# Deep recommendation head: the first tower in step 3, quartered tower layers, paired dense seeds, no dummy matmuls

## The diff under test

`TOWER_STEPS` goes from (2, 8, 13) to (3, 8, 13), and the products of a tower step are split by `others` at 20, 26 and 31 for the first pair and at 12, 20 and 28 for the other two. Where one block-diagonal matmul per half batch did both lookups of a pair in a layer, each lookup now has its own matmul, on its own quarter of the array in layer 1 (64 rows, 64 columns) and with 64 rows and 32 columns in layer 2. The dense layers put the two halves of the batch on the two halves of the partitions: one ScalarE activation in place of two, and seeds that alternate between row halves. The upper seed rows are read by VectorE from PSUM in place of ScalarE writing them out. All `keep_warm` matmuls are gone, as are the zeroings of `w1` and `w2`; some small loads move to other queues, and the weights of steps 1 to 3 are asked for once those of step 0 have landed. Where round 3 begins, VectorE makes the tails before it spreads.

```diff
-    TOWER_STEPS = (2, 8, 13)
+    TOWER_STEPS = (3, 8, 13)
...
+            sp.wait_ge(early_w_loaded[1], 2 * 16)
             for s in range(1, W_RING):
                 load_weights(sp, s)
...
+            for side in range(2):
+                at = slice(E * side, E * side + E)
+                sp.dma_start(w1[at, :, :], sw1[1 + side:F:2].rearrange("f e h -> e f h")).then_inc(pairs_loaded, 16)
+                for h in range(NH):
+                    sp.dma_start(w2[at, h, :, :], sw2[1 + (side + h) % 2:F:2].rearrange("f h o -> h f o")
+                                 ).then_inc(pairs_loaded, 16)
...
+                pool.dma_start(bias_lane[:, 0:1], bass.AP(db2.tensor, 16, [[1, 16], [0, 8], [1, 1]])
+                               ).then_inc(bias_lane_loaded, 16)
+                pool.dma_start(bias_lane[:, 1:2], bass.AP(db2.tensor, 0, [[0, P // S_OUT], [1, S_OUT], [1, 1]])
+                               ).then_inc(bias_lane_loaded, 16)
...
-            for h in range(NH):
-                act.wait_ge(dense_layer1, h + 1)
-                nc.scalar.activation(hidden_d[:, cols(h)].rearrange("p (b n) -> p b n", b=2),
-                                     psum[0:E, 2 + 2 * h:4 + 2 * h, 0:2 * P], ACT.Relu, bias=bias1_d[:]
-                                     ).then_inc(hidden_d_ready, 1)
+            act.wait_ge(bias_d_loaded, 2 * 16)
+            act.wait_ge(dense_layer1, 4)
+            nc.scalar.activation(hidden_d[:].rearrange("p (b n) -> p b n", b=2), psum[:, 2:4, 0:2 * P], ACT.Relu,
+                                 bias=bias1_d[:]).then_inc(hidden_d_ready, 1)
...
-            def lane_rows(n, h, side, bank):
-                act.wait_ge(seed_done, n + 1)
-                nc.scalar.activation(rows[:, 0, side, cols(h)], psum[:, bank, :], ACT.Identity,
-                                     bias=bias_lane[:, side:side + 1]).then_inc(lane_ready, 1)
+            def lower_rows(h):
+                act.wait_ge(seed_done, h + 1)
+                nc.scalar.activation(rows[:, 0, 1, cols(h)], psum[:, h, :], ACT.Identity, bias=bias_lane[:, 1:2]
+                                     ).then_inc(lane_ready, 1)
...
+            nc.scalar.copy(w2_lane_first[:].rearrange("p (r q) -> p r q", r=S_OUT),
+                           w2_first[:].unsqueeze(2).to_broadcast([P, S_OUT, P // S_OUT])).then_inc(w2_first_ready, 1)
...
-            v.memset(w1[:], 0.0).then_inc(pairs_zeroed, 1)
-            v.memset(w2[:], 0.0).then_inc(pairs_zeroed, 1)
...
-                dve.wait_ge(lane_ready, 2 * h + 1)
+                dve.wait_ge(lane_ready, h + 1)
                 v.stream_shuffle(prod[:, 0, u, cols(h)], rows[:, 0, 1, cols(h)], spread_mask(0, u)
                                  ).then_inc(early_spread, 1)
-                dve.wait_ge(lane_ready, 2 * h + 2)
+                dve.wait_ge(bias_lane_loaded, 2 * 16)
+                dve.wait_ge(seed_done, NH + h + 1)
                 dve.wait_ge(early_spread, n + 1)
-                ins = v.tensor_tensor(prod[:, 0, u, cols(h)], prod[:, 0, u, cols(h)], rows[:, 0, 0, cols(h)], ALU.mult)
+                ins = v.scalar_tensor_tensor(out=prod[:, 0, u, cols(h)], in0=psum[:, 6 + h, :], scalar=bias_lane[:, 0:1],
+                                             in1=prod[:, 0, u, cols(h)], op0=ALU.add, op1=ALU.mult)
...
-                spread_lower(s)
-                product_tails(s - 1)
+                if s == FIRST[3]:
+
+                    product_tails(s - 1)
+                    spread_lower(s)
+                else:
+                    spread_lower(s)
+                    product_tails(s - 1)
                 multiply(s)
...
-            def keep_warm(n):
-                for _n in range(n):
-                    pe.matmul(psum[:, 5, 0:2 * P], warm[:, 0:P], warm[:], start=True, stop=True)
-
-            pe.wait_ge(warm_ready, 1)
-            keep_warm(10)
...
-            keep_warm(3)
...
-            for q in range(4):
-                at = slice(32 * q, 32 * q + D_DENSE)
-                ins = pe.matmul(psum[0:E, 2 + q, 0:2 * P], w1_d[at, :], dense_t[at].rearrange("p a n -> p (a n)"),
-                                start=True, stop=True)
-                if q % 2:
-                    ins.then_inc(dense_layer1, 1)
+            for h in range(NH):
+                for j in range(2):
+                    q = 2 * h + j
+                    at = slice(32 * q, 32 * q + D_DENSE)
+                    pe.matmul(psum[E * h:E * h + E, 2 + j, 0:2 * P], w1_d[at, :],
+                              dense_t[at].rearrange("p a n -> p (a n)"), start=True, stop=True).then_inc(dense_layer1, 1)
             pe.wait_ge(tok_checked, 1)
...
-            for h, (lower_bank, upper_bank) in enumerate(((1, 0), (7, 6))):
-                pe.wait_ge(hidden_d_ready, h + 1)
-                pe.matmul(psum[:, lower_bank, :], w2_lane_d[:, 1, :], hidden_d[:, cols(h)], start=True, stop=True
-                          ).then_inc(seed_done, 1)
-                pe.matmul(psum[:, upper_bank, :], w2_lane_d[:, 0, :], hidden_d[:, cols(h)], start=True, stop=True
-                          ).then_inc(seed_done, 1)
+            pe.wait_ge(hidden_d_ready, 1)
+            for side, bank in ((1, 0), (0, 6)):
+                for h in range(NH):
+                    at = slice(E * h, E * h + E)
+                    pe.matmul(psum[:, bank + h, :], w2_lane_d[at, side, :], hidden_d[at, :], start=True, stop=True
+                              ).then_inc(seed_done, 1)
...
-            keep_warm(6)
             pe.wait_ge(early_w_head, 1)
+            pe.wait_ge(lane_ready, NH)
...
             def layer1(p):
                 for h in range(NH):
                     pe.wait_ge(in_t_ready, NH * p + h + 1)
-                    pe.matmul(psum[:, tower_bank(h), :], w1[:, p, :], tower_in_t[:, p, cols(h)],
-                              start=True, stop=True).then_inc(layer1_done, 1)
+                    for side in range(2):
+                        at, to = E * side, E * ((side + h) % 2)
+                        pe.matmul(psum[to:to + E, tower_bank(h), :], w1[at:at + E, p, :],
+                                  tower_in_t[at:at + E, p, cols(h)], start=True, stop=True).then_inc(layer1_done, 1)
 
             def layer2(p):
                 for h in range(NH):
                     pe.wait_ge(hidden_ready, NH * p + h + 1)
-                    pe.matmul(psum[0:2 * S_OUT, tower_bank(h), :], w2[:, p, :], hidden[:, p, cols(h)],
-                              start=True, stop=True).then_inc(layer2_done, 1)
+                    for side in range(2):
+                        at, to = E * ((side + h) % 2), 2 * S_OUT * h + S_OUT * side
+                        pe.matmul(psum[to:to + S_OUT, tower_bank(h), :], w2[at:at + E, h, p, :],
+                                  hidden[at:at + E, p, cols(h)], start=True, stop=True).then_inc(layer2_done, 1)
 
             def tower_step(p, step, parity):
                 low = [(term, u, bank) for term in range(3) for u in range(2) for bank in range(SPARE)]
-                pe.wait_ge(w_head_ready, step + 1)
-                pe.wait_ge(x_head_ready, step + 1)
-                for term, u, bank in low[0:12]:
-                    product(bank, term, parity, u)
+
+                def others(first, last):
+                    for n in range(first, last):
+                        if n == 0:
+                            pe.wait_ge(w_head_ready, step + 1)
+                            pe.wait_ge(x_head_ready, step + 1)
+                        elif n == 12:
+                            pe.wait_ge(w_tail_ready, step + 1)
+                        elif n == 24:
+                            pe.wait_ge(x_tail_ready, step + 1)
+                        term, u, bank = low[n]
+                        product(bank, term, parity, u)
+
+
+                a, b, c = (20, 26, 31) if p == 0 else (12, 20, 28)
+                others(0, a)
                 transposes(p)
-                pe.wait_ge(w_tail_ready, step + 1)
-                for term, u, bank in low[12:20]:
-                    product(bank, term, parity, u)
+                others(a, b)
                 layer1(p)
-                for term, u, bank in low[20:24]:
-                    product(bank, term, parity, u)
-                pe.wait_ge(x_tail_ready, step + 1)
-                for term, u, bank in low[24:28]:
-                    product(bank, term, parity, u)
+                others(b, c)
                 layer2(p)
-                for term, u, bank in low[28:36]:
-                    product(bank, term, parity, u)
+                others(c, 36)
```

More of the change, by code:

```diff
@@ L101, in rec_kernel @@
         ident = sb("ident", [P, P])
-        warm = sb("warm", [P, 2 * P], F32R)
         dense_in = sb("dense_in", [P, BT, D_PAD])
         dense_t = sb("dense_t", [P, 2, P])
-        hidden_d = sb("hidden_d", [E, B])
+        hidden_d = sb("hidden_d", [P, HALF])
         w1_d = sb("w1_d", [P, E])
-        w2_d = sb("w2_d", [E, S_OUT])
-        w2_lane_d = sb("w2_lane_d", [E, 2, P])
```

(78 more changed lines are left out.)

## The program it belongs to

```python
dense_out = jnp.maximum(dense_features @ dw1 + db1, 0.0) @ dw2 + db2
matches = sparse_features[:, :, None] == tokenizers[None, None, :]
idx = jnp.argmax(matches, axis=2)
gathered = emb_tables[jnp.arange(emb_tables.shape[0])[None, :], idx]
h = jnp.maximum(jnp.einsum('bfe,feh->bfh', gathered, sw1) + sb1, 0.0)
sparse_out = jnp.einsum('bfh,fho->bfo', h, sw2) + sb2
concat = jnp.concatenate([dense_out, sparse_out.reshape(sparse_out.shape[0], -1)], axis=1)
outer = jnp.einsum('bi,bj->bij', concat, concat)
flattened = outer.reshape(concat.shape[0], -1)
logits = jnp.maximum(flattened @ pw1 + pb1, 0.0) @ pw2 + pb2
return jax.nn.sigmoid(logits).squeeze()
```

## Baseline

| | |
|---|---|
| median of 3 runs | 1447.36 us (1443.21 to 1447.52) |
| the profiled execution, its time and span | 1449.35 us, span 1447.7 us |
| TensorE busy | 1433.1 us (99%) |
| VectorE busy | 1198.0 us (83%) |
| ScalarE busy | 397.2 us (27%) |
| dummy matmuls (L834), records | 19, 4.9 us |
| start of the first product | 15.19 us |
| chain that ended last | PE 96%, POOL 2%, DMA 1%, issue 1% |

### One profiled run, no edit

One profiled execution on the slowest core, in us unless ns is written; L12 is line 12 of the kernel. 1 busy time (PEld: TensorE's weight loads), 2 busy tenths in 40 slices (PEclk: granted clock), 3 DMA queues, 4 the chain that ended last, 5 costly groups with the idle time before them and its releaser, 6 DMA issues.

```text
span 1447.7 us, 15141 instructions
## 1 busy us (share of the span) xinstructions
PE 1433.1 (99%) x6269; PEld 1174.5 (81%) x6269; DVE 1198.0 (83%) x1066; ACT 397.2 (27%) x305; POOL 80.6 (6%) x64
## 2 busy tenths in 40 slices
PE   9799999999999999999999999999999999999999
PEld 6587878888888888888888888888888888888886
DVE  7687878888888888888888888888888888888883
ACT  4323233222222222222222222222222222322323
POOL 7860000000000000000000000000000000000000
PEclk8999999999999999999999999999999999999999
DMA  7564753333342432422334332252232332234420
GB/s 208 130 165 115 174 141 116 104 117 98 103 129 87 131 102 87 132 100 87 101 108 139 99 103 87 93 168 87 94 109 87 121 111 87 90 111 118 146 86 1
DMA packets 70467, 161.89 MB, mean 112 GB/s; under 512 B 13095, under 2 KB 13095, under 8 KB 70440
## 3 DMA queue, kind: packets, MB, share of 16 engines
q1 hardware_dynamic: 67536, 158.18, 35.8%
q0 software_dynamic: 1792, 1.84, 0.6%
q10 hardware_dynamic: 1112, 1.59, 0.4%
HBM read 160.52 MB, written 1.05 MB: 112 GB/s over the span
## 4 chain that ended last, share of the span: by engine, by line
PE 96%; POOL 2%; DMA 1%; issue 1%; ACT 0%; DVE 0%; POOLq 0%
PE psum L870 95%; POOL tower_in L460 2%; DMA tower_in<-in_L_rec_emb_tables,row 1%; POOL first_in L434 1%; PE psum L979 0%; PE psum L973 0%; PE psum L967 0%; DMA query<-in_r_sparse_features 0%; ACT result L600 0%; PE psum L1035 0%; DVE tower_in_t L825 0%; ACT hidden L595 0%; DVE row L626 0%; DVE found L624 0%; DVE valid L622 0%
## 5 line engine op out<-in xcount | busy, mean ns | idle before, releaser
L870 PE MATMUL psum<-x_head,w_tail 128*128 128x512 f32 x2056 | 496.2, 391 | 0.0
L870 PE MATMUL psum<-x_head,w_head 128*128 128x512 f32 x2056 | 494.1, 390 | 0.0
L870 PE MATMUL psum<-x_tail,w_head 128*128 128x512 f32 x2056 | 493.3, 389 | 0.0
L870 PEld LDWEIGHTS psum<-x_tail,w_head 128*128 128x128 f32 x2056 | 385.6, 188 | 83.2 <-issue 3.2
L870 PEld LDWEIGHTS psum<-x_head,w_tail 128*128 128x128 f32 x2056 | 386.6, 188 | 81.8 <-issue 1.9
L870 PEld LDWEIGHTS psum<-x_head,w_head 128*128 128x128 f32 x2056 | 387.0, 188 | 80.6 <-ACT x_head L513 0.2
L495 ACT CAST w_head<-w_ij 128x1024 fp32r<-128x1024 f32 x128 | 134.6, 1052 | 992.4 <-PE psum L870 992.4
L707 DVE TENSOR_TENSOR w_tail<-w_ij,w_head 128x1024 fp32r<-128x1024 f32 x129 | 157.6, 1222 | 218.2 <-ACT w_head L495 218.2
L726 DVE STREAM_SHUFFLE prod<-rows 128x1024 f32<-128x1024 f32 x252 | 326.6, 1351 | 0.0
L713 DVE TENSOR_TENSOR x_tail<-prod,x_head 128x2048 fp32r<-128x2048 f32 x128 | 293.5, 2293 | 9.4 <-ACT x_head L500 9.4
L738 DVE TENSOR_TENSOR prod<-prod,rows 128x2048 f32<-128x2048 f32 x125 | 288.7, 2310 | 0.0
(11 more groups left out here) (76 smaller groups left out, 89.1 us busy)
## 6 DMA issues: line engine op xcount, KB each, us to landing
w_ij<-in_L_rec_pw SPq DMA_DIRECT2D x256, 256.0 KB, 3.0
w_ji<-in_L_rec_pw SPq DMA_DIRECT2D x119, 512.0 KB, 4.8
rows<-features_dram SPq DMA_DIRECT2D x39, 512.0 KB
w_ji<-in_L_rec_pw SPq DMA_DIRECT2D x16, 256.0 KB, 5.0
rows<-features_dram SPq DMA_DIRECT2D x28, 128.0 KB
tower_in<-in_L_rec_emb_tables,row POOLq DMA_INDIRECT x48, 4.1
features_dram<-feat ACTq DMA_DIRECT2D x3, 256.0 KB, 2.9
w_ij<-in_L_rec_pw ACTq DMA_DIRECT2D x1, 256.0 KB, 5.8
```

The costliest lines, as they stand in the source:

```text
L870: return pe.matmul(psum[:, bank, :], w[:, parity, u, nt * P:(nt + 1) * P], x[:, parity, u, cols(h)], start=start, stop=stop)
```

## On the chip

About level: a run takes 0.38% less time than it did.

The changed kernel took 1442.31 us (median of 18 runs, 1440.51 to 1444.06), the kernel before 1447.29 us beside it (18 runs, 1442.01 to 1451.31): a ratio of 0.9962, 95% interval 0.9951 to 0.9973. That is 5 us faster, where 14.6 us had been forecast. The profiled execution of the changed kernel took 1442.68 us with a span of 1441.0 us; the one of before took 1449.35 us, which is 2.1 us above its median of 18 runs.

The account below looks back on a forecast made before the run. The prediction took TensorE to bound the kernel: 1447.4 us, less 10.0 us for the gather wait and its clock, less 4.6 us for the tower layers, start 0, gives 1432.8 us; predicted 1433 us, between 1427 and 1440 us.

Parts of the forecast that it names:

- the wait: First tower stage: TensorE idle 7.85 us, from 44.3 to 52.18 us, until the first pair's last gathered rows land.
- I expect the whole 7.85 + 2.2 = 10.0 us back: First tower stage moved to step 3: 7.85 us idle for gathered rows and 2.2 us of lost clock both regained.
- The base of the sum: The kernel before's 1447.4 us, from which the forecast subtracted its gains.
- The tiled layers: Six tower layers: four overlapping quarter-size matmuls cut each from 1.72 to about 0.95 us, 4.6 us in all.
- The start: Before the first products: earlier seeds and longer low clock counted as cancelling, 0 us.
- the paired seeds: At the start: they bring the first products forward by 1 to 2 us.
- a longer stretch of low clock: At the start: without dummy matmuls the clock stays low one to two us longer.
- The strongest way to the other side: Quarter-size matmuls do not overlap (+10.3 us), clock low for some 8 us more (+4 us): about 1452 us; slower 0.02.

Follow-up runs that it names:

- the move alone: The kernel before with the first tower in step 3, its split of the products and VectorE's order at round 3; 1445.07 us, ratio 0.9975.

## Looking back

### Why the prediction was right about the direction and wrong about the size

**The main cause of the outcome: the wait was traded for another.** The forecast was 1433 us (1427 to 1440), a gain of 14.6 us; the kernel took 1442.31 us against 1447.29 us. The step that failed is "I expect the whole 7.85 + 2.2 = 10.0 us back". The gain was real up to step 4: with the move alone TensorE began step 4 10.1 us sooner. But the tower is not only fed by the gathers; it also makes the features that the steps from 6 on read back through DRAM. With the move alone these rows were asked for no sooner than before (at 67.7 us, not 67.5 us), though TensorE by then ran 10 us ahead of the old schedule; in the changed kernel, which began step 1 2.6 us later, they were asked for at 69.7 us. And they took longer: the weights of two steps were asked for right behind them, not those of one, and they needed 15.6 us and not 13.0 us. In the changed kernel they landed at 85.9 us, VectorE had stood idle for 11.2 us, and TensorE then waited 1.7 us in step 6 and 2.6 us at the second tower. With the weights of steps 8 and 9 held back until the rows had landed, the rows came at 79.3 us, both waits were gone, and the kernel took 1436.88 us: 5.4 us of the missing 9.5. The sum had followed the tower's input to the end and its output not at all.

**The base of the sum came from another execution than its terms.** With the move alone the kernel took 1445.07 us, 2.4 us less than the 1447.51 us beside it, though its profile showed 4.5 us less than the profile of before. The sum subtracted 10.0 us, read from a profiled execution of 1449.35 us, from a median of 1447.4 us. The kernel before scatters over 9 us in 18 runs, the changed one over 3.6 us; part of the scatter before is probably the wait for the gathers itself, so a wait read in an execution 2.0 us above that median is likely not the median's wait; no run separates this. Profile against profile the sum does close: 10.0 us for the wait and its clock and 4.1 us for the layers, less 1.1 us for the later step 1, is 13.0 us, and the spans of the kernel before and of the changed kernel with the weights held back differ by 13.0 us (1447.7 and 1434.7 us). So the 10.0 us were there to be had, once the rows no longer came late.

**The tiled layers: right, a little under.** Forecast 0.8 us for each of six layers, 4.6 us. The first layer fell from 1.72 to 1.02 us and the second from 1.86 to 0.99 us; the products right behind them took 0.2 us longer (2.04 us for eight, against 1.85), so a tower stage gained 8.13 - 6.76 = 1.37 us and three of them 4.1 us. The four quarter-size matmuls do overlap. The Trainium skill, page "TensorEngine Tiling (Array Packing)", section "Key Properties", says that different tiles can run in parallel; the 1.02 us for four, beside 1.72 us for two full ones, agrees.

**The start: near zero as forecast, by other terms than given.** The forecast let the paired seeds (a gain of 1 to 2 us) cancel against a longer stretch of low clock. The paired seeds did take 3.8 us and not 6.2 us. But they began 1.8 us later (9.44 us against 7.65 us), since their weights, loaded twice on ScalarE's queue, could be spread at 8.9 us only and not at 6.1 us, and the first product came 0.3 us sooner (14.85 us against 15.19 us). The clock was back at full speed by 19 us before, and without the dummies only between 20 and 21 us in two profiles and after 23 us in a third, that of the changed kernel, which looks 2.6 us worse by step 1. But with the old start put back into the kernel with held weights it took 1436.63 us against 1436.88 us, and the dummy matmuls alone, put back into the changed kernel, gave 1442.34 us against 1442.31 us: neither can be told from zero. With the dummy matmuls back the first products ran at full clock and TensorE waited for every set of their heads. The starts overlap in the profiles too, though they lean to the old one: step 1 began at 30.6, 30.5 and 31.9 us with the old start. A loss below 1 us by the new one stays possible. The Trainium skill, page "TensorE: Matmul & The Clock Gate", section "What's actually happening", says that the number of matmuls at low clock varies from run to run of one kernel. The new start agrees: with no edit near it, the granted clock between 21 and 22 us was 0.50, 1.00 and 1.00 in three profiles, and step 1 began at 33.14, 31.67 and 31.8 us.

**The account.** Forecast 1432.8; the base, 2.0 us below the execution from which the 10.0 us were read, +2.0; the layers, +0.5; step 1 later in the profile with the rows' delay removed than in that of before, +1.1; that profile's execution below the median of its runs, +0.5; that is 1436.9, the time measured with the rows' delay removed; the late rows, +5.4; together 1442.3 us. How much of the 1.1 us is chance and how much the new start is not shown.

**The strongest way to the other side** was said to be quarter-size matmuls that do not overlap and a long low clock, 1452 us. Neither came. The threat that did come, the tower's output being late for a TensorE that runs ahead, was not among the rivals.

### What to carry to other kernels

When a stage is moved later to hide its input, follow its output as far: who reads it, by which path, and how much slack is left once everything else runs ahead by what the move gains. And where a late transfer is critical, look at what its own queue asks for right behind it: a block on that queue gathers up loads that nobody needs yet. With the move in place, letting them wait was worth 5.4 us here, where the move alone had brought 2.4 us; without the move it was not tried. Take the terms of a sum and its base from the same execution.

### What the runs showed of the hardware

- Loads asked for behind others on the same queue slow those ahead. From the second row load to VectorE going on it took 10.5 us with nothing behind it, 13.0 us with the weights of one step behind it (68.07 to 81.11 us in the kernel before) and 15.6 us with those of two steps (70.28 to 85.86 us in the changed kernel); a step's weights are 1 MB in the issues of the trace, as the two row loads are. Between 76 and 80 us the DMA engines were busy all the time with two steps' weights behind the rows, and 29% of it with none. The Trainium skill, page "DMA: Bandwidth & Descriptors", section "Queues, rings and completion order", says that each engine consumes a ring's descriptors in order, though a later one may finish its write first. By the order alone the rows would land at one time whatever stands behind them, and these three differ by 5 us. How the later loads get in is not shown here.
- Two row halves of the array wrote into one PSUM bank at the same time, on different halves of its partitions: in layer 1 both lookups of a half batch share a bank, and the four matmuls took 1.02 us, less than two full ones one after the other (1.72 us). If a quarter-size matmul lasts as long as a full one of the same 512 columns, one at a time in each of the two banks would have needed those 1.72 us. The Trainium skill, page "TensorEngine Tiling (Array Packing)", section "Gotcha 1: PSUM Pressure", has it that different row tiles cannot access one bank simultaneously; for this use, with each row half in its own half of the bank's partitions, the measurement decides.
- A wait of 2.6 us cost clock in one profile and not in another: in the chain that ended last the eight products behind the second tower's transposes took 2.59 us with the move alone, at a granted clock of 0.50 between 119 and 121 us, and 1.84 us in the changed kernel, at 1.00.
